# Four-layer graph network on one core: a tanh, a split and two exponentials moved on ScalarE, one product's low part on VectorE

## Chip, cores and metric

One core of a Trainium2 chip runs the whole program. The metric is the time of one execution on the device in microseconds (us).

## What is computed

64 graphs of 128 nodes with 256 features pass through four layers, each as `x = x + layer(relu(layernorm(x)))`, all with one 0/1 adjacency matrix `adj`. The third layer, a gated recurrence of three steps, and the second, attention, are the ones that the change touches:

```python
h = relu(layernorm(x)); x = x + gat(h, adj)
h = relu(layernorm(x)); x = x + attention(h, adj)     # 8 heads
    q, k, v = h @ Wq + bq, h @ Wk + bk, h @ Wv + bv
    attn = softmax(q k^T / sqrt(32) + (1 - adj) * -1e9)
    out  = (attn v) @ Wo + bo
h = relu(layernorm(x)); x = x + gated(h, adj)
    for _ in range(3):
        a = adj @ h                                   # in and out matrices are both adj
        z = sigmoid([a, a] w3 + h u3 + b)
        r = sigmoid([a, a] w4 + h u3 + b)
        h = (1 - z) * h + z * tanh([a, a] w5 + (r * h) u5 + b)
h = relu(layernorm(x)); x = x + (adj @ h) @ W + bias
```

## The kernel before, in words

The graphs are taken in 16 groups of 4, so a group is a tile of 128 partitions by 512 columns for each half of the features (`CHUNKS` is 2, index c). Every product is made of fp16 halves: a value is split into a high part (ScalarE casts or adds the bias, functions with `_high`) and a low part (the value less its high part, functions with `_low`, on VectorE or GpSimd), and `product` (line 61) adds high times high, high times low and low times high in PSUM.

`graph_layers` runs the first three layers as one software pipeline (`pipeline`, lines 412 to 420): a body with index g works on the recurrence of groups g and g - 1, on the attention of group g + 2 and on the projections of group g + 3, on the first layer of groups g + 5 and g + 6. Bodies -6 to -1 fill the pipeline (`fill`), body 0 is the first full one, bodies 2 to 7 are three rounds of a loop of two bodies, and the last ones run with ever fewer stages. `conv_layer` follows. There is no planner: each engine's order of work is the order in which its `body` function calls the helpers, semaphores join the engines, and each engine works strictly in its order.

A body has three slots of one recurrence step each: slot 0 is step 1 of group g - 1, slot 1 step 0 of group g, slot 2 step 2 of group g - 1. In `body` of each engine `step` is the slot's own step and `before` the step of the slot ahead of it, whose second half (candidate, new state) is finished while the next begins. On TensorE (PE, `body` at line 1640) a slot is: `neighbours` (adj times h into `a_ps`), `gate_from_h`, in slots 0 and 2 a graph's scores (`score_graph`), `gates_from_a` (reset gate, then update gate, both in `gate_ps`), side work, `candidate` (w5 and u5 products into `a_ps` again), side work. The points that matter:

- `neighbours` writes `a_ps`, which still holds the candidate's sum of the step before, so each half waits until ScalarE's tanh of that half has read it (`new_ready`, line 1468).
- `score_graph(now, 3)`, in slot 2, waits until VectorE has made k's low part of the group in front, since k's sum lies in the same PSUM banks (`side_ps`) (`k_lo`, line 1528).
- `gates_from_a` waits for the sums' low part (`a_low`, semaphore `a_lo`), and the update gate's product for ScalarE's tanh of the reset gate (`r_ready`, line 1492).

After ScalarE (ACT) has the tanh of the candidate (`candidate`, line 1172), GpSimd (POOL) takes the difference to h (`change`, line 935), VectorE (DVE) makes the new h (`renew`, lines 712 and 716), ACT its high part (`h_high`, line 1182), POOL its low part (`h_low`, line 940), and a DMA of SyncE (SP) turns it for a later slot. For attention, `exponential(x, h)` (line 1218) makes four exponentials of 128 columns each, of graph x and half h of its heads, `prob_high` (line 1227) the high part, `prob_low` (line 985, POOL) the low part, and a DMA turns them. `fresh_split` (line 1148) is the cast of the first layer's normalised rows. `project_high` (line 1206) and `project_low` (line 765) split q and k.

Of the kernel before, what the change touches and what calls it, by code (L numbers as in the profile page):

```python
# [147 lines left out]
def graph_layers(nc, sem, dram, k):  # L148

    with ExitStack() as ctx:  # L150
# [164 lines left out]
        k_hi = sem("att_k_hi")  # L315
# [226 lines left out]
        def _(dve):  # L542
# [219 lines left out]
            def project_low(at, hi, lo, dst, bias):  # L762
                for c in range(CHUNKS):
                    dve.wait_ge(hi, at.index * CHUNKS + c + 1)
                    dve.scalar_tensor_tensor(dst[at.parity][:, LO, c, :], front_of(at)[:, c, :], bias[:, c:c + 1],
                                             dst[at.parity][:, HI, c, :], ALU.add, ALU.subtract).then_inc(lo, 1)
# [67 lines left out]
            def body(now):  # L834
                if now.filling:
                    return fill(now)
                step, before = now.steps[0], now.before[0]
                if now.mid:
                    edge_max(now.mid)
                if now.now:  # L840
                    v_low(now.now)
                if step:
                    a_low(step)
                if before:
                    renew(before)
                if now.scored(0):
                    mask(now.scored(0), 0)
                    mask(now.scored(0), 1)
                if step:
                    reset(step)  # L850
                if now.ended:
                    finish(now.ended)
                others(now, 0)
                if now.start:
                    rows_low(gru, now.start, streams[now.g.parity].rows)
                if now.mid:
                    wh_low(now.mid)
                if now.mid:
                    edge_mask(now.mid)
                renorm(now, 0)  # L860
                if now.fresh:
                    fresh_stats(now.fresh)
                if now.scored(1):
                    mask(now.scored(1), 0)

                step, before = now.steps[1], now.before[1]
                if step:
                    a_low(step)
                if now.scored(1):
                    mask(now.scored(1), 1)  # L870
                if before:
                    renew(before)
                others(now, 1)
                if now.front:
                    project_low(now.front, q_hi, q_lo, qT, k.bias_q)
                if step:
                    reset(step)
                renorm(now, 1)
                if now.scored(2):
                    mask(now.scored(2), 0)  # L880
                    mask(now.scored(2), 1)
                others(now, 2)
                if now.mid:
                    edge_total(now.mid)

                step, before = now.steps[2], now.before[2]
                if step:
                    a_low(step)
                if now.front:
                    project_low(now.front, k_hi, k_lo, kT, k.bias_k)  # L890
                if before:
                    renew(before)
                renorm(now, 2)
                if now.scored(3):
                    mask(now.scored(3), 0)
                    mask(now.scored(3), 1)
                if now.norm:
                    normal_stats(now.norm)
                if step:
                    reset(step)  # L900
                others(now, 3)
                if now.mid:
                    layer_out(now.mid)
                renorm(now, 3)
                if now.late:
                    moments(gru, now.late)
                if now.norm:
                    rows_low(att, now.norm, att_rows)
# [185 lines left out]
        def _(act):  # L1094
# [95 lines left out]
            def rh_high(step):  # L1190
                for c in range(CHUNKS):
                    act.wait_ge(rh_full, step.n * CHUNKS + c + 1)
                    act.copy(rh[:, HI, c, :], r[:, c, :]).then_inc(rh_hi, 1)  # L1193
# [118 lines left out]
            def body(now):  # L1312
                if now.filling:
                    return fill(now)
                step, before = now.steps[0], now.before[0]
                if before:
                    candidate(before)
                if now.mid:
                    edge_leaky(now.mid)
                if now.now:  # L1320
                    v_high(now.now)
                if step:
                    a_high(step)
                if now.scored_last():
                    prob_high(now.scored_last())
                if now.mixed_last():
                    mixed_high(now.mixed_last())
                if step:
                    reset(step)
                if now.start:  # L1330
                    act.wait_ge(att.rows_lo, (now.norm.index if now.norm else GROUPS) * CHUNKS)
                    normalise(gru, now.start)
                if step:
                    rh_high(step)
                if now.start:
                    if now.vacated:
                        act.wait_ge(a_ready, (now.vacated.n + 1) * CHUNKS)
                    rows_high(gru, now.start, streams[now.g.parity].rows)
                if now.mid:
                    wh_high(now.mid)  # L1340
                if now.scored(0):
                    exponential(now.scored(0), 0)
                if step:
                    update(step)
                if now.scored(0):
                    exponential(now.scored(0), 1)
                if now.mixing(0):
                    mixed_high(now.mixing(0))

                step, before = now.steps[1], now.before[1]  # L1350
                if before:
                    candidate(before)
                if step:
                    a_high(step)
                if now.scored(0):
                    prob_high(now.scored(0))
                if now.scored(1):
                    exponential(now.scored(1), 0)
                if before:
                    h_high(before)  # L1360
                if now.front:
                    project_high(now.front, q_ready, q_hi, qT, k.bias_q)
                if now.mixing(1):
                    mixed_high(now.mixing(1))
                if step:
                    reset(step)
                if now.scored(1):
                    exponential(now.scored(1), 1)
                if step:
                    rh_high(step)  # L1370
                if now.mid:
                    edge_exponential(now.mid)
                    edge_high(now.mid)
                if now.scored(1):
                    prob_high(now.scored(1))
                if now.fresh:
                    fresh(now)
                if step:
                    update(step)
                if now.fresh:  # L1380
                    fresh_split(now)
                if now.scored(2):
                    exponential(now.scored(2), 0)
                    exponential(now.scored(2), 1)

                step, before = now.steps[2], now.before[2]
                if before:
                    candidate(before)
                if now.mixing(2):
                    mixed_high(now.mixing(2))  # L1390
                if now.front:
                    project_high(now.front, k_ready, k_hi, kT, k.bias_k)
                if step:
                    a_high(step)
                if now.scored(2):
                    prob_high(now.scored(2))
                if before:
                    h_high(before)
                if step:
                    reset(step)  # L1400
                    rh_high(step)
                if now.scored(3):
                    exponential(now.scored(3), 0)
                if step:
                    update(step)
                if now.scored(3):
                    exponential(now.scored(3), 1)
                if now.mid:
                    layer_exp(now.mid)
                if now.norm:  # L1410
                    normal_rows(now)
# [491 lines left out]
```

## Time and profile before

| | |
|---|---|
| runs, median (lowest to highest) | 1364.0 us (1364.0 to 1365.33), 3 runs |
| the profiled execution | 1362.64 us |
| its span, first to last instruction | 1360.9 us |
| TensorE matmul busy | 1164.8 us, 86% of the span |
| ScalarE busy | 936.7 us, 69% |
| VectorE busy | 930.7 us, 68% |
| GpSimd busy | 874.4 us, 64% |
| mean granted TensorE clock | 0.957 of full speed |

The profiled execution lies 1.36 us below the median. Filling the pipeline takes about the first 230 us, the layers' full pipeline runs to about 1250 us, and the last layer follows. A busy share over the whole span mixes these stages. In the timelines a row is one instruction or several alike in a row; "[0.69 <-ACT mid_new L1172]" says that the engine sat idle for 0.69 us before the row and what ended it. An instruction's end and the next one's start may overlap by some 0.1 us.

### The profile page before, as it was taken

The numbers are of one execution on the slowest core, as the hardware profiler recorded it, in microseconds if no ns is written. First come the engines' busy times: TensorE is split into PE (matmuls) and PEld (weight loads), VectorE is DVE, ScalarE is ACT, GpSimd is POOL, SyncE is SP. The second block draws the span as 40 slices with busy tenths as digits, with TensorE's granted clock in tenths as the row PEclk, the third lists the DMA queues.
The fourth block names the chain that finished last, engine by engine and source line by source line (L and its number), as shares of the span: only waits on it lengthen the run. The fifth ranks groups of instructions, "written<-read, shape, count | busy, mean of one in ns | idle before, by whom it ended". The sixth has DMA issues, their size and how long they took to land. (4 is left out here: it accounts for less than half of the span.)

```text
span 1360.9 us, 29772 instructions
## 1 busy us (share of the span) xinstructions
PE 1164.8 (86%) x10214; PEld 687.0 (50%) x10214; DVE 930.7 (68%) x2743; ACT 936.7 (69%) x1931; POOL 874.4 (64%) x843
## 2 busy tenths in 40 slices
PE   2466676999999999999999999999999999975676
PEld 1333344555555546454646464655555555432565
DVE  6766765769585768676868686777674764533897
ACT  3557767777777677777878787877676764442574
POOL 2534547577777677767777777767576666442785
PEclk9777788999999999999999999999999999997899
DMA  6334644253536453654455343444334441100123
GB/s 199 75 65 90 117 78 98 60 112 69 110 71 109 73 109 71 109 72 91 89 83 94 73 92 68 97 77 76 71 71 85 68 91 43 32 16 16 47 92 108
DMA packets 372625, 111.14 MB, mean 82 GB/s; under 512 B 352128, under 2 KB 372352, under 8 KB 372480
## 3 DMA queue, kind: packets, MB, share of 16 engines
q1 hardware_dynamic: 372480, 109.29, 40.8%
q8 instruction: 81, 1.33, 0.4%
q14 instruction: 64, 0.52, 0.1%
HBM read 12.79 MB, written 8.39 MB: 16 GB/s over the span
## 5 line engine op out<-in xcount | busy, mean ns | idle before, releaser
L61 PE MATMUL mid_gate_ps<-mid_aT,w_split 128*128 128x512 f16 x1152 | 259.4, 379 | 6.9 <-ACT mid_r L1187 6.9
L61 PEld LDWEIGHTS mid_gate_ps<-mid_aT,w_split 128*128 128x128 f16 x1152 | 109.2, 98 | 143.0 <-ACT mid_r L1187 15.2
L985 POOL TENSOR_TENSOR mid_prob<-mid_score,mid_prob 128x512 f16<-128x512 f32 x128 | 167.6, 1330 | 11.6 <-ACT mid_prob L1227 11.6
L946 POOL TENSOR_TENSOR mid_rh<-mid_r,mid_rh 128x512 f16<-128x512 f32 x96 | 109.7, 1165 | 97.4 <-ACT mid_rh L1193 97.4
L935 POOL TENSOR_TENSOR mid_new<-mid_new,mid_h 128x512 f32<-128x512 f32 x96 | 121.4, 1283 | 68.7 <-ACT mid_new L1172 68.5
L1218 ACT ACTIVATE mid_score<-mid_score,mid_row_min 128x128 f32<-128x128 f32 x512 | 160.4, 392 | 7.5 <-DVE mid_row_min L735 7.5
L735 DVE CUSTOM_DVE_ANT_0 mid_score<-mid_side_ps,mask_bias 128x128 f32<-128x128 f32 x512 | 113.6, 283 | 34.4 <-issue 16.8
L61 PE MATMUL mid_a_ps<-mid_aT,w_split 128*128 128x512 f16 x576 | 132.4, 379 | 3.8 <-DVE x_res L724 3.8
L61 PE MATMUL mid_gate_ps<-mid_hT,w_split 128*128 128x512 f16 x576 | 133.5, 382 | 0.0
L61 PE MATMUL mid_a_ps<-mid_rh,w_split 128*128 128x512 f16 x576 | 132.3, 379 | 1.1 <-POOL mid_rh L946 0.8
L940 POOL TENSOR_TENSOR mid_hT<-mid_h,mid_hT 128x512 f16<-128x512 f32 x64 | 72.8, 1158 | 88.4 <-ACT mid_hT L1182 88.4
L697 DVE TENSOR_TENSOR mid_aT<-mid_a_ps,mid_aT 128x512 f16<-128x512 f32 x96 | 63.7, 687 | 84.1 <-ACT mid_aT L1177 84.1
L1187 ACT ACTIVATE mid_r<-mid_gate_ps,bias_r 128x512 f32<-128x512 f32 x96 | 64.3, 685 | 65.7 <-PE mid_gate_ps L61 64.6
L991 POOL TENSOR_TENSOR mid_mixed_split<-mid_mixed,mid_mixed_split 128x256 f16<-128x256 f32 x64 | 49.2, 769 | 88.6 <-ACT mid_mixed_split L1234 88.6
L712 DVE SCALAR_TENSOR_TENSOR mid_new<-mid_z,mid_new 128x512 f32<-128x512 f32 x96 | 91.4, 990 | 16.1 <-POOL mid_new L935 16.1
L1193 ACT CAST mid_rh<-mid_r 128x512 f16<-128x512 f32 x96 | 57.0, 615 | 58.0 <-DVE mid_r L704 57.9
L704 DVE SCALAR_TENSOR_TENSOR mid_r<-mid_r,mid_h 128x512 f32<-128x512 f32 x96 | 80.2, 862 | 23.7 <-ACT mid_r L1187 23.7
L754 DVE TENSOR_TENSOR x_res<-x_res,mid_side_ps 128x256 f32<-128x256 f32 (+1 forms) x64 | 26.5, 415 | 99.6 <-PE mid_side_ps L61 99.6
L61 PE MATMUL mid_a_ps<-adjT,mid_rows 128*128 128x128 f16 x1152 | 75.4, 222 | 22.2 <-DMA mid_rows<-mid_hT 10.9
L1182 ACT CAST mid_hT<-mid_h 128x512 f16<-128x512 f32 x64 | 39.2, 618 | 79.8 <-DVE mid_h L716 79.8
L61 PEld LDWEIGHTS mid_a_ps<-mid_rh,w_split 128*128 128x128 f16 x576 | 55.5, 98 | 71.8 <-POOL mid_rh L946 6.4
L1172 ACT ACTIVATE mid_new<-mid_a_ps,bias_h 128x512 f32<-128x512 f32 x96 | 62.2, 683 | 41.8 <-PE mid_a_ps L61 36.9
(165 smaller groups left out, 2653.2 us busy)
## 6 DMA issues: line engine op xcount, KB each, us to landing
x_res<-in_x SPq DMA_DIRECT2D x16, 512.0 KB, 4.3
out<-x_res SPq DMA_DIRECT2D x16, 512.0 KB, 2.9
setup_raw<-in_weights SPq DMA_DIRECT2D x1, 2304.0 KB, 12.5
setup_raw<-in_weights SPq DMA_DIRECT2D x1, 1024.0 KB, 6.7
mid_probT<-mid_prob SPq DMA_TRANSPOSE x64, 4.5
mid_mixedT<-mid_mixed_split SPq DMA_TRANSPOSE x64, 2.6
setup_rows<-in_rows SPq DMA_DIRECT2D x1, 512.0 KB, 5.1
mid_rows<-mid_hT SPq DMA_TRANSPOSE x32, 4.2
```

The source lines that it names most:

```text
L61: last = pe.matmul(out, stationary(a, c), moving(b, c), start=start and c == 0 and n == 0, stop=stop and c == chunks - 1 and n == len(PART ...
L697: dve.tensor_tensor(aT[:, LO, c, :], a_ps[:, c, :], aT[:, HI, c, :], ALU.subtract).then_inc(a_lo, 1)
L704: dve.scalar_tensor_tensor(r[:, c, :], r[:, c, :], 1.0, step.st.h[:, c, :], ALU.add, ALU.mult).then_inc(rh_full, 1)
L712: dve.scalar_tensor_tensor(new[:, c, :], z[:, c, :], 1.0, new[:, c, :], ALU.add, ALU.mult).then_inc(gated_ready, 1)
L735: last = dve.tensor_tensor_reduce(score[x.parity][:, 4 * h + i, :], side_ps[:, i, nodes(h)], k.mask_bias[:, 0, :], -scale, FAR, ALU.add, A ...
L935: pool.tensor_tensor(new[:, c, :], new[:, c, :], step.st.h[:, c, :], ALU.subtract).then_inc(change_ready, 1)
L940: pool.tensor_tensor(step.st.hT[:, LO, c, :], step.st.h[:, c, :], step.st.hT[:, HI, c, :], ALU.subtract).then_inc(h_lo, 1)
L946: pool.tensor_tensor(rh[:, LO, c, :], r[:, c, :], rh[:, HI, c, :], ALU.subtract).then_inc(rh_lo, 1)
L985: pool.tensor_tensor(prob[x.parity][:, LO, heads(h), :], score[x.parity][:, heads(h), :], prob[x.parity][:, HI, heads(h), :], ALU.subtract ...
L1172: act.activation(new[:, c, :], a_ps[:, c, :], ACT.Tanh, bias=k.bias_h[:, c:c + 1]).then_inc(new_ready, 1)
L1187: act.activation(r[:, c, :], gate_ps[:, c, :], ACT.Tanh, scale=0.5, bias=k.bias_r[:, c:c + 1]).then_inc(r_ready, 1)
L1218: last = act.activation(score[x.parity][:, i, :], score[x.parity][:, i, :], ACT.Exp, scale=-1.0, bias=row_min[:, x.parity, i:i + 1])
```

## The change

All of it lies in the order of calls. On ACT, in slot 2's part of a body, `candidate(before)` (the candidate's tanh of slot 1's step) is called directly behind `update(step)` of slot 1, ahead of `fresh_split` and of the exponentials of the body's graph 2; these are taken apart, half 0 ahead of the mixed rows' high part, half 1 behind `a_high`; and `prob_high` of graph 2 stands behind the reset gate's `rh_high`. On DVE, k's low part (`project_low`) stands ahead of the sums' (`a_low`). No instruction is added or taken out, and PE, POOL and SP keep their order.

```diff
--- before.py
+++ after.py
@@ -884,10 +884,10 @@
                     edge_total(now.mid)
 
                 step, before = now.steps[2], now.before[2]
+                if now.front:
+                    project_low(now.front, k_hi, k_lo, kT, k.bias_k)
                 if step:
                     a_low(step)
-                if now.front:
-                    project_low(now.front, k_hi, k_lo, kT, k.bias_k)
                 if before:
                     renew(before)
                 renorm(now, 2)
@@ -1377,15 +1377,14 @@
                     fresh(now)
                 if step:
                     update(step)
+
+                step, before = now.steps[2], now.before[2]
+                if before:
+                    candidate(before)
                 if now.fresh:
                     fresh_split(now)
                 if now.scored(2):
                     exponential(now.scored(2), 0)
-                    exponential(now.scored(2), 1)
-
-                step, before = now.steps[2], now.before[2]
-                if before:
-                    candidate(before)
                 if now.mixing(2):
                     mixed_high(now.mixing(2))
                 if now.front:
@@ -1393,12 +1392,14 @@
                 if step:
                     a_high(step)
                 if now.scored(2):
-                    prob_high(now.scored(2))
+                    exponential(now.scored(2), 1)
                 if before:
                     h_high(before)
                 if step:
                     reset(step)
                     rh_high(step)
+                if now.scored(2):
+                    prob_high(now.scored(2))
                 if now.scored(3):
                     exponential(now.scored(3), 0)
                 if step:
```

ACT, from slot 1's update gate (`mid_z`) to slot 2's reset gate and what follows it, in the kernel before. In the names, `mid_att_rows` is the fresh split, `mid_score` the exponentials, `mid_new` the candidate's tanh, `mid_mixed_split` the mixed rows' high part, `mid_kT` k's, `mid_aT` the sums', `mid_prob` the probabilities' and `mid_hT` the state's high part, and `mid_rh` that of r times h:

```order
L1200 ACTIVATE mid_z<-mid_gate_ps,bias_z 128x512 x2
L1148 CAST mid_att_rows<-mid_full 128x1024
L1218 ACTIVATE mid_score<-mid_score,mid_row_min 128x128 x8
L1172 ACTIVATE mid_new<-mid_a_ps,bias_h 128x512 x2
L1234 CAST mid_mixed_split<-mid_mixed 128x256
L1206 ACTIVATE mid_kT<-mid_side_ps,bias_k 128x512 x2
L1177 CAST mid_aT<-mid_a_ps 128x512 x2
L1227 CAST mid_prob<-mid_score 128x512 x2
L1182 CAST mid_hT<-mid_h 128x512 x2
L1187 ACTIVATE mid_r<-mid_gate_ps,bias_r 128x512 x2
L1193 CAST mid_rh<-mid_r 128x512 x2
```

and in the changed one:

```order
L1200 ACTIVATE mid_z<-mid_gate_ps,bias_z 128x512 x2
L1172 ACTIVATE mid_new<-mid_a_ps,bias_h 128x512 x2
L1148 CAST mid_att_rows<-mid_full 128x1024
L1218 ACTIVATE mid_score<-mid_score,mid_row_min 128x128 x4
L1234 CAST mid_mixed_split<-mid_mixed 128x256
L1206 ACTIVATE mid_kT<-mid_side_ps,bias_k 128x512 x2
L1177 CAST mid_aT<-mid_a_ps 128x512 x2
L1218 ACTIVATE mid_score<-mid_score,mid_row_min 128x128 x4
L1182 CAST mid_hT<-mid_h 128x512 x2
L1187 ACTIVATE mid_r<-mid_gate_ps,bias_r 128x512 x2
L1193 CAST mid_rh<-mid_r 128x512 x2
L1227 CAST mid_prob<-mid_score 128x512 x2
```

The tanh has moved up past nine instructions (one cast, eight exponentials), four exponentials have moved down past the sums' high part, and the two casts of the probabilities from ahead of the state's high part to behind that of r times h.

DVE, from the first layer's reciprocal of row sums in slot 1 to slot 2's new state (`mid_new` and `mid_h` are the two halves of `renew`), before:

```order
L666 RECIPROCAL mid_gat_inv<-mid_gat_row_sum 128x4
L697 TENSOR_TENSOR mid_aT<-mid_a_ps,mid_aT 128x512 x2
L765 SCALAR_TENSOR_TENSOR mid_kT<-mid_side_ps,bias_k,mid_kT 128x512 x2
L712 SCALAR_TENSOR_TENSOR mid_new<-mid_z,mid_new 128x512 x2
L716 SCALAR_TENSOR_TENSOR mid_h<-mid_new,mid_h 128x512 x2
```

and in the changed kernel:

```order
L666 RECIPROCAL mid_gat_inv<-mid_gat_row_sum 128x4
L765 SCALAR_TENSOR_TENSOR mid_kT<-mid_side_ps,bias_k,mid_kT 128x512 x2
L697 TENSOR_TENSOR mid_aT<-mid_a_ps,mid_aT 128x512 x2
L712 SCALAR_TENSOR_TENSOR mid_new<-mid_z,mid_new 128x512 x2
L716 SCALAR_TENSOR_TENSOR mid_h<-mid_new,mid_h 128x512 x2
```

The two instructions of k's low part and the two of the sums' low part have changed places.

## Rows read from the trace of the kernel before

**Rows 1.** Windows of 100 us. Columns: stretch, length, busy us (instructions) of PE, PEld, DVE, ACT, POOL; clock; DMA; GB/s

```profile
600.00:700.00 100.00, 96.22 (x874) 55.31 (x875) 72.72 (x230) 80.80 (x174) 73.14 (x68) 1.00 0.45 81
```

**Rows 2.** PE's waits, 270 to 900 us. Columns: who <- for whom: us in total, times, longest

```profile
PE mid_side_ps L1540 <- DVE mid_kT L765: 8.2, 9, 1.0
PE mid_a_ps L61 <- ACT mid_new L1172: 6.6, 7, 2.4
PE mid_gate_ps L61 <- ACT mid_r L1187: 3.9, 9, 0.4
...
PE mid_side_ps L61 <- DMA mid_probT<-mid_prob: 3.0, 3, 1.1
```

**Rows 3.** PE's timeline from slot 1 of one body on. Columns: start, us, instruction [idle <- releaser]

```profile
625.73 2.75 PE L61 MATMUL mid_a_ps<-mid_rh,w_split 128*128 128x512 f16 x12
...
629.61 2.75 PE L61 MATMUL mid_side_ps<-mid_att_hT,w_split 128*128 128x512 f16 x12
633.05 1.51 PE L61 MATMUL mid_a_ps<-adjT,mid_rows 128*128 128x128 f16 x24 [0.69 <-ACT mid_new L1172]
...
638.19 0.51 PE L1540 MATMUL mid_side_ps<-mid_kT,mid_qT 32*128 32x128 f16 x24 [1.03 <-DVE mid_kT L765]
...
657.65 1.50 PE L61 MATMUL mid_a_ps<-adjT,mid_rows 128*128 128x128 f16 x24
...
668.79 0.76 PE L61 MATMUL mid_side_ps<-mid_v,mid_probT 128*128 128x33 f16 x24 [0.43 <-DVE mid_row_min L735]
```

**Rows 4.** PE's timeline elsewhere: body 0, and the start of a loop round

```profile
220.60 0.51 PE L1540 MATMUL mid_side_ps<-mid_kT,mid_qT 32*128 32x128 f16 x24 [3.55 <-DVE mid_kT L765]
...
588.31 1.51 PE L61 MATMUL mid_a_ps<-adjT,mid_rows 128*128 128x128 f16 x24 [2.43 <-ACT mid_new L1172]
```

**Rows 5.** ACT's timeline, the same body, slot 1 to the next body's start

```profile
627.91 1.24 ACT L1200 ACTIVATE mid_z<-mid_gate_ps,bias_z 128x512 f32<-128x512 f32 x2
629.05 1.03 ACT L1148 CAST mid_att_rows<-mid_full 128x1024 f16<-128x1024 f32 x1
629.98 2.44 ACT L1218 ACTIVATE mid_score<-mid_score,mid_row_min 128x128 f32<-128x128 f32 x8
632.33 1.24 ACT L1172 ACTIVATE mid_new<-mid_a_ps,bias_h 128x512 f32<-128x512 f32 x2
...
633.76 1.26 ACT L1206 ACTIVATE mid_kT<-mid_side_ps,bias_k 128x512 f16<-128x512 f32 x2
634.92 1.06 ACT L1177 CAST mid_aT<-mid_a_ps 128x512 f16<-128x512 f32 x2
...
639.97 1.22 ACT L1182 CAST mid_hT<-mid_h 128x512 f16<-128x512 f32 x2 [2.95 <-DVE mid_h L716]
...
645.61 1.22 ACT L1193 CAST mid_rh<-mid_r 128x512 f16<-128x512 f32 x2 [3.25 <-DVE mid_r L704]
...
650.86 1.06 ACT L1163 ACTIVATE mid_gat_y<-mid_gat_y 128x1024 f32<-128x1024 f32 x1 [0.52 <-DVE x_res L686]
...
656.10 1.26 ACT L1172 ACTIVATE mid_new<-mid_a_ps,bias_h 128x512 f32<-128x512 f32 x2
```

**Rows 6.** DVE's timeline, slot 2, and slot 0 of the next body

```profile
635.53 1.29 DVE L697 TENSOR_TENSOR mid_aT<-mid_a_ps,mid_aT 128x512 f16<-128x512 f32 x2 [3.52 <-ACT mid_aT L1177]
636.74 1.40 DVE L765 SCALAR_TENSOR_TENSOR mid_kT<-mid_side_ps,bias_k,mid_kT 128x512 f16<-128x512 f32 x2
638.05 1.28 DVE L712 SCALAR_TENSOR_TENSOR mid_new<-mid_z,mid_new 128x512 f32<-128x512 f32 x2
...
660.88 3.34 DVE L712 SCALAR_TENSOR_TENSOR mid_new<-mid_z,mid_new 128x512 f32<-128x512 f32 x2
```

**Rows 7.** POOL's timeline, slot 2, and slot 0 of the next body

```profile
633.08 2.50 POOL L935 TENSOR_TENSOR mid_new<-mid_new,mid_h 128x512 f32<-128x512 f32 x2 [3.79 <-ACT mid_new L1172]
...
640.66 2.28 POOL L940 TENSOR_TENSOR mid_hT<-mid_h,mid_hT 128x512 f16<-128x512 f32 x2 [4.46 <-ACT mid_hT L1182]
...
659.74 2.36 POOL L969 TENSOR_TENSOR x_res<-x_res,mid_gat_y 128x1024 f32 x1
```

## Prediction

> **What bounds the kernel now.** I read the windows of 100 us first. In the full pipeline PE is busy 96.2 of 100 us at a granted clock of 1.00, its upper level of 2.4 GHz, while ACT has 80.8, POOL 73.1 and DVE 72.7 [rows 1]. So PE is the bound, and a change of order can only win PE's few idle microseconds. Second, the list of PE's waits says which they are [rows 2]: over 630 us and nine bodies 8.2 us for k's low part, 6.6 us for the candidate's tanh, 3.9 us for the reset gate's tanh, 3.0 us for a transposed probability tile. Third, PE's timeline of one body puts them in order of time [rows 3]: in slot 2 `neighbours` starts 0.69 us late behind the tanh, the scores 1.03 us late behind k's low part, the update gate's product, in between, 0.43 us late behind the reset tanh (3.9 us in nine waits) [rows 2]; slot 0 of the next body then starts without a wait, and 0.43 us are lost there to VectorE's masks. One of the tanh waits, 2.43 us, stands at the start of a loop round in slot 0 [rows 4], where nothing is moved; 6.6 - 2.43 = 4.2 us are the tanh waits of slot 2.
>
> Last, ACT's timeline says why the tanh is late [rows 5]. PE has the first half of the candidate's sum halfway through the product that begins at 625.73, at about 627.1 [rows 3]. ACT comes out of the update gate at 629.05, but goes on to the fresh split (0.93 us to the next start) and eight exponentials (2.35), and starts the tanh only at 632.33. With its first half done at about 633.0, PE starts at 633.05.
>
> **Part 1, ACT's order: the body around 633.** The tanh now starts at 629.05, when its sum has been there for 1.9 us, and its first half is done at 629.7. PE needs it at 629.61 + 2.75 = 632.36: a wait of 0.69 gone, 2.6 us to spare. Behind the tanh ACT does the pair of tanhs (1.14), the split (0.93), four exponentials (1.2), the mixed rows' high part (0.29, from 633.47 to 633.76), all from the pitches in [rows 5]: k's high part starts at 632.6 instead of 633.76, and k's sum (632.36) is ready. It ends at 633.8, and the sums' high part takes until 634.7. Then four exponentials until 635.9. They cost nothing, since ACT idled 2.95 us ahead of `h_high` [rows 5]; without that cover they would delay the new state by up to 1.2 us.
>
> **Part 2, DVE's order.** k's low part no longer waits behind the sums'. With its first high half at 632.6 + 0.68 = 633.3 and a pair of 1.31 (636.74 to 638.05) it ends at 634.6. PE needs it after `neighbours` and `gate_from_h`, which took 638.19 - 1.03 - 633.05 = 4.11 us: 632.36 + 4.11 = 636.5. The 1.03 us are gone with 1.9 to spare. The sums' low part follows, 634.6 + 1.2 = 635.9, needed at 636.9, 1.0 to spare: the new position puts nothing on the path. `renew` then starts at 635.9 instead of 638.05 [rows 6], 2.1 us earlier; its input, POOL's difference, follows the tanh (633.08 before, about 629.8 now) [rows 7] and is long done. State, reset tanh and POOL's low parts move up by the same 2.1 us, PE's gate product by about 1.7, so the reset wait of 0.43 shrinks to about 0.1.
>
> **Part 3, the probabilities' split.** Two casts, about 1.0 us as the sums' pair takes, move behind `rh_high`, ahead of which ACT idled 3.25 us [rows 5] that they no longer use. From there on ACT is only 2.1 - 1.0 = 1.1 us earlier than before, or 1.6 if the 0.52 us that it idled ahead of the first layer's output, at 650.86 [rows 5], absorb its part. So slot 2's own tanh starts at 654.5 instead of 656.10, done at 655.2; PE, 2.0 us ahead, wants it at 657.65 - 2.0 = 655.65. It fits, by 0.4 us. In slot 0 DVE follows ACT (1.6 earlier) while PE is 2.0 earlier, so the masks' wait of 0.43 can grow by up to 0.45 a body.
>
> Here a price is unknown. In slot 0 the first pair of `renew` took 3.34 us beside POOL's work, where in slot 2, with POOL idle from about 636.2 to 640.66, it took 1.28 [rows 6, 7]: 2.06 us are lost beside POOL. POOL gets 0.5 us further ahead of DVE there, so between 0 and 0.5 us of that loss goes. The growth of the masks' wait is thus between 0 and 0.45 a body, and I take 0.25, the middle, as the rows favour neither end.
>
> The Trainium skill, "SBUF — State Buffer", section "Who interferes with whom", has it that of a VectorE instruction with two inputs in SBUF and a GpSimd one that reads SBUF the first to start holds the shared ports for its whole length, and the other stands still. By that rule all of the 0.5 us would come back, and the sum below would be 17.3 instead of 15.0.
>
> **The sum.** Nine bodies [rows 2]: tanh waits 4.2; k's waits 8.2; reset waits 0.3 x 9 = 2.7; less the masks' 0.25 x 9 = 2.3. Body 0, where k's wait is 3.55 us [rows 4], has k's high part earlier by one group of exponentials, 1.2. The three bodies behind 900 us that still have k: 0.3 each, 1.0. Together 4.2 + 8.2 + 2.7 - 2.3 + 1.2 + 1.0 = 15.0 us. The profiled execution's 1362.64 becomes 1347.6; it lies 1.36 below the median of 1364.0, so I forecast 1349.0 for the median.
>
> **The rivals.**
> A, the forecast: the waits go and stay gone. All cover is visible in the same body, in every step over 0.4 us.
> B, slot 0 takes part of it back. If the 0.5 us of idle do not absorb, the tanh is done at 655.7, PE waits 0.1, and the masks' wait grows by 2.0 - 1.05 = 0.95: 1.05 a body too little, (2.0 - 1.05) x 9 = 8.6 us with little else: 1355.4. For it: ACT is 81% busy and cannot catch up. Against it: in slot 0 ACT waits for PE's reset sum in any case.
> C, nothing moves: the ring of state, transposes and probabilities bounds, and PE, once earlier, waits for a DMA. In three of nine bodies it does so already, 3.0 us in all [rows 2]. Against it: those rows also show the other six without. 1363 to 1364.
> D, slower: slot 2's tanh becomes the bound. Four exponentials and two casts, 2.2 us, now lie between `a_high` and it. If `renew` did not come earlier (POOL's difference or k's high part late), nothing would pay for them: done at 656.8 + 2.2 = 659.0 against PE's 657.65, 1.35 us a body where there was no wait, over twelve bodies 16, less the up to 12.4 of the removed waits: about 1368. It decides from the point where `renew` gains under 1.0 us; I expect 2.1.
> E, slower by the ports: the moved `renew` of slot 2 falls beside POOL and pays 2.06 for its first pair, as in slot 0: 18.5 us in nine bodies, against 15.0, 1367.5. It needs POOL to have work with large tiles between 635.9 and the state's split; the mixed rows' low part comes before, the state's after [rows 7]. The skill's page above would name this the same lock.
> That the change does not do what it says is ruled out by the order of instructions, which shows the calls moved.
>
> **How the numbers follow.** A 0.62, B 0.22, C 0.07, D 0.05, E 0.04. About 0.2%, 2.7 us, is what a measurement of this kernel can tell from no change. Faster by more: A and nearly all of B, 0.82; within it: C and B's tail, 0.09; slower: D and E, 0.09. The range: A's bounds are 4.5 us less (masks at no growth, all of the 0.43) and some 5 more, 1343 to 1354; to leave out no more than 2 in 10 it must take in most of B, to 1360. Low end 1343.
>
> **What would show it.** Right: in slot 2 of the full bodies no wait of PE for k's low part and none for the tanh; `renew` 2 us nearer to the update gate's tanh; the reset wait under 0.3; a masks' wait of 0.4 to 0.9 in slot 0. PE's busy share in the windows rises from 96 to about 98 of 100. Wrong: a wait of PE at the start of slot 0 for `mid_new` in ordinary bodies (B, D); a growing wait for the transposes (C); `renew` in slot 2 above 1.5 us a pair (E); or ACT standing behind the update gate for the candidate's sum, which I put at zero.

## Result: 1340.45 us, 24.8 us less, and the profile after

| | before | changed |
|---|---|---|
| median (lowest to highest), 6 runs each | 1365.28 us (1364.0 to 1366.04) | 1340.45 us (1338.64 to 1342.9) |
| ratio, 95% interval | | 0.9822 (0.9809 to 0.9836) |
| profiled execution, its span | 1362.64, 1360.9 us | 1342.9, 1341.1 us |

The direction was forecast and its mechanism too, but 15 us were forecast and 24.8 measured: 1340.45 lies below the range's low end of 1343. Of the 24.8 us 1.3 are the kernel before, whose median was 1364.0 when the forecast was made. First the stretch that answers to [rows 1], in the columns of that group:

```profile
600.00:700.00 100.00, 98.11 (x881) 55.36 (x870) 74.22 (x240) 79.67 (x169) 77.69 (x72) 1.00 0.48 90
```

PE is busy 98.1 of 100 us instead of 96.2, at the same clock. PE's waits in the same stretch of work as [rows 2]:

```profile
PE mid_a_ps L61 <- ACT mid_new L1172: 4.3, 2, 2.2
PE mid_side_ps L61 <- DVE mid_row_min L735: 3.2, 6, 0.7
PE mid_side_ps L61 <- DMA mid_probT<-mid_prob: 3.0, 3, 1.1
PE mid_gate_ps L61 <- ACT mid_r L1187: 0.7, 3, 0.2
...
```

The 8.2 us for k's low part are gone. Of the 6.6 for the tanh two waits are left, both at the start of a loop round; the reset gate's have fallen from 3.9 to 0.7, while the masks' wait and the three waits for a transposed tile stand. PE's timeline of the body that answers to [rows 3]; its columns are as there:

```profile
620.15 2.75 PE L61 MATMUL mid_side_ps<-mid_att_hT,w_split 128*128 128x512 f16 x12
622.74 1.50 PE L61 MATMUL mid_a_ps<-adjT,mid_rows 128*128 128x128 f16 x24
624.08 2.75 PE L61 MATMUL mid_gate_ps<-mid_hT,w_split 128*128 128x512 f16 x12
626.77 0.51 PE L1541 MATMUL mid_side_ps<-mid_kT,mid_qT 32*128 32x128 f16 x24
...
630.20 2.76 PE L61 MATMUL mid_gate_ps<-mid_aT,w_split 128*128 128x512 f16 x12 [0.22 <-ACT mid_r L1187]
...
646.02 1.50 PE L61 MATMUL mid_a_ps<-adjT,mid_rows 128*128 128x128 f16 x24
...
657.28 0.76 PE L61 MATMUL mid_side_ps<-mid_v,mid_probT 128*128 128x33 f16 x24 [0.57 <-DVE mid_row_min L735]
...
666.94 1.51 PE L61 MATMUL mid_a_ps<-adjT,mid_rows 128*128 128x128 f16 x24
```

`neighbours` of slot 2 starts at 622.74 without a wait, and the scores start at 626.77 without one. The reset wait is 0.22, the masks' 0.57 instead of 0.43. ACT and DVE, answering to [rows 5, 6]:

```profile
619.62 1.25 ACT L1172 ACTIVATE mid_new<-mid_a_ps,bias_h 128x512 f32<-128x512 f32 x2
620.76 1.05 ACT L1148 CAST mid_att_rows<-mid_full 128x1024 f16<-128x1024 f32 x1
621.69 1.29 ACT L1218 ACTIVATE mid_score<-mid_score,mid_row_min 128x128 f32<-128x128 f32 x4
...
623.17 1.27 ACT L1206 ACTIVATE mid_kT<-mid_side_ps,bias_k 128x512 f16<-128x512 f32 x2
624.32 1.07 ACT L1177 CAST mid_aT<-mid_a_ps 128x512 f16<-128x512 f32 x2
625.26 1.30 ACT L1218 ACTIVATE mid_score<-mid_score,mid_row_min 128x128 f32<-128x128 f32 x4
628.34 1.22 ACT L1182 CAST mid_hT<-mid_h 128x512 f16<-128x512 f32 x2 [1.77 <-DVE mid_h L716]
...
633.98 1.22 ACT L1193 CAST mid_rh<-mid_r 128x512 f16<-128x512 f32 x2 [3.25 <-DVE mid_r L704]
635.11 1.14 ACT L1227 CAST mid_prob<-mid_score 128x512 f16<-128x512 f32 x2
...
639.63 1.05 ACT L1163 ACTIVATE mid_gat_y<-mid_gat_y 128x1024 f32<-128x1024 f32 x1
...
644.87 1.26 ACT L1172 ACTIVATE mid_new<-mid_a_ps,bias_h 128x512 f32<-128x512 f32 x2
```

```profile
623.90 1.41 DVE L765 SCALAR_TENSOR_TENSOR mid_kT<-mid_side_ps,bias_k,mid_kT 128x512 f16<-128x512 f32 x2 [1.34 <-ACT mid_kT L1206]
625.22 1.28 DVE L697 TENSOR_TENSOR mid_aT<-mid_a_ps,mid_aT 128x512 f16<-128x512 f32 x2
626.42 1.28 DVE L712 SCALAR_TENSOR_TENSOR mid_new<-mid_z,mid_new 128x512 f32<-128x512 f32 x2
...
649.65 3.07 DVE L712 SCALAR_TENSOR_TENSOR mid_new<-mid_z,mid_new 128x512 f32<-128x512 f32 x2
```

Measured from the start of slot 2's `neighbours`, `renew` comes 626.42 - 622.74 = 3.68 us later, where it was 638.05 - 633.05 = 5.00 [rows 3, 6]. The forecast put it at 635.9 against 632.36, 3.54. ACT idles 1.77 us ahead of the state's high part, and the tanh at the body's end has its first half done at 645.56, 0.46 ahead of PE's 646.02; 0.4 was forecast.

How much time each part of a body lost can be read from the starts of `neighbours`, one a slot. The first row below is slot 1 of the changed kernel, the two others are the slots 1 ahead of and behind [rows 3] in the trace of before:

```profile
600.19 1.51 PE L61 MATMUL mid_a_ps<-adjT,mid_rows 128*128 128x128 f16 x24
...
609.62 1.51 PE L61 MATMUL mid_a_ps<-adjT,mid_rows 128*128 128x128 f16 x24
...
678.45 1.51 PE L61 MATMUL mid_a_ps<-adjT,mid_rows 128*128 128x128 f16 x24
```

From slot 1 to slot 2 it takes 622.74 - 600.19 = 22.55 us in the changed kernel and took 633.05 - 609.62 = 23.43 before, 0.88 more, though its row says 0.69 [rows 3]. From slot 2 to slot 0 the two took 24.60 and 23.28 us, 1.32 less, from slot 0 to slot 1 20.80 and 20.92. The sums of such differences against the trace of before, in us (the first three columns hold bodies 1 to 9, each kernel has one trace, and the variants are those of the experiments below):

| kernel | slot 1 to 2 | slot 2 to 0 | slot 0 to 1 | bodies 10 to 12 |
|---|---|---|---|---|
| changed | -5.2 | -13.5 | -0.2 | -2.6 |
| changed, again | -4.9 | -13.1 | -0.1 | -2.6 |
| VectorE's order only | -0.5 | -8.8 | +0.6 | -2.6 |
| ScalarE's order only | -5.1 | -3.0 | +2.5 | +0.1 |
| tanh only | -5.0 | +5.6 | +0.1 | 0.0 |
| tanh and VectorE's order | -5.3 | -3.7 | +0.5 | -2.5 |
| exponentials only | -5.1 | -3.6 | +0.6 | 0.0 |
| exponentials and VectorE's order | -5.5 | -13.3 | -1.4 | -2.6 |
| changed, written out | -8.9 | -16.5 | -1.1 | -1.3 |
| the same, split put back | -8.9 | -16.5 | -2.2 | -3.2 |
| the same, masks first as well | -8.9 | -16.6 | -5.7 | -6.4 |

The third column is the least certain. Single bodies at the start of a loop round differ there by up to 1 us between two traces of the changed kernel, and where body 0 ran 3 us shorter (changed again, ScalarE's order only), the slot behind it took 1.0 to 1.2 us more.

### The profile page after: what moved, and what is told of

Its sections match the earlier page's. It is cut to its first block and busy times, and to the rows that moved or that the text cites. A ratio compares the mean times of both kernels' runs of the same rounds, so it can differ in the third digit from the quotient of the medians.

```text
span 1341.1 us, 29772 instructions
## 1 busy us (share of the span) xinstructions
PE 1164.1 (87%) x10214; PEld 689.6 (51%) x10214; DVE 924.4 (69%) x2743; ACT 939.1 (70%) x1931; POOL 875.6 (65%) x843
## 3 DMA queue, kind: packets, MB, share of 16 engines
q8 instruction: 81, 1.33, 0.4%
## 5 line engine op out<-in xcount | busy, mean ns | idle before, releaser
L712 DVE SCALAR_TENSOR_TENSOR mid_new<-mid_z,mid_new 128x512 f32<-128x512 f32 x96 | 88.0, 955 | 15.7 <-POOL mid_new L935 15.6
L61 PE MATMUL mid_a_ps<-adjT,mid_rows 128*128 128x128 f16 x1152 | 76.1, 223 | 18.4 <-DMA mid_rows<-mid_hT 10.9
L61 PEld LDWEIGHTS mid_a_ps<-mid_aT,w_split 128*128 128x128 f16 x576 | 54.7, 98 | 63.8 <-DVE x_res L724 4.0
## 6 DMA issues: line engine op xcount, KB each, us to landing
setup_raw<-in_weights SPq DMA_DIRECT2D x1, 2304.0 KB, 13.5
```

The lines of the kernel that those rows point to most:

```text
L61: last = pe.matmul(out, stationary(a, c), moving(b, c), start=start and c == 0 and n == 0, stop=stop and c == chunks - 1 and n == len(PART ...
L712: dve.scalar_tensor_tensor(new[:, c, :], z[:, c, :], 1.0, new[:, c, :], ALU.add, ALU.mult).then_inc(gated_ready, 1)
```

## Experiments

Medians are of 5 to 6 runs (12 for the tanh alone). The experiments were made in three groups of four, and each is compared with the kernel before of its own group: 1363.67 us for the first four, 1364.31 for the next four (tanh and VectorE's order, tanh put back, split put back, loop written out), 1363.7 for the last four. Ratios are the safer comparison between groups.

**VectorE's order alone.**

```diff
-                if step:
-                    a_low(step)
                 if now.front:
                     project_low(now.front, k_hi, k_lo, kT, k.bias_k)
+                if step:
+                    a_low(step)
```

> Only DVE's order is changed (k's low part ahead of the sums'), ACT as before. Theory W (each wait is priced by itself, the two parts add up): k's high part comes no earlier (ACT at 633.8 to 634.9 in the body around 633), k's low part ends at about 635.7 instead of 638.1, against PE's need at 637.2, so the k wait goes entirely, 1.1 us a body; the tanh wait stays; the sums' low part ends at about 637.3, so the gates start on time or 0.1 late. About 10 us less than before. Rival (the order of DVE does nothing without ACT's): under 3 us less.

Measured 1352.19 us, 11.5 less (ratio 0.9914, 0.99 to 0.9929): theory W. The ordinary bodies lose 1.03 to 1.06 us from slot 2 to slot 0, the three at a round's end 0.73 to 0.92; no wait for k's low part is left between 270 and 900 us, and the tanh wait stays.

**ScalarE's order alone.** The changed kernel with `a_low` put back ahead of `project_low`.

> Only ACT's order is changed, DVE's as before. Theory W: the tanh wait goes (5.2 us over nine bodies); k's low part stands behind the sums' and ends 1.2 us later than in the changed kernel, at 0.1 to 0.7 us before or after PE's need, so most of the k wait goes as well: some 12 to 16 us less than before, that is 4 to 10 us above the changed kernel. Rival (all comes from ACT, DVE's exchange is idle): within 2 us of the changed kernel.

Measured 1355.68 us, 8.0 less (0.9937, 0.9921 to 0.9953). The direction is W's, the size is missed: 12 to 16 were expected, since most of k's wait was to go. Half of it is still there, and the reset wait at its full 3.9:

```profile
PE mid_side_ps L1541 <- DVE mid_kT L765: 4.1, 6, 0.8
PE mid_gate_ps L61 <- ACT mid_r L1187: 3.9, 9, 0.4
```

**The tanh alone.**

```diff
                 if step:
                     update(step)
+
+                step, before = now.steps[2], now.before[2]
+                if before:
+                    candidate(before)
                 if now.fresh:
                     fresh_split(now)
...
-
-                step, before = now.steps[2], now.before[2]
-                if before:
-                    candidate(before)
```

> Of the change only the tanh's new place; both exponential groups stay together ahead of the mixed rows' high part, the probabilities' split stays ahead of the state's, DVE as before. Theory W: the tanh wait goes (5 us), k's high part is no earlier than before, so the k wait stays and grows by what PE is earlier (0.9 us a body) since k's chain hangs on ACT: nearly nothing gained, 0 to 4 us less than before. Rival (the tanh frees PE and that is what counts): 5 us or more less.

Measured 1365.64 us, 12 runs: ratio 1.0008 (0.9999 to 1.0018), nothing gained. The trace shows where the 5.0 us went that slot 1 to 2 gave:

```profile
PE mid_side_ps L1540 <- DVE mid_kT L765: 13.3, 9, 1.9
```

```profile
635.32 1.50 PE L61 MATMUL mid_a_ps<-adjT,mid_rows 128*128 128x128 f16 x24
...
641.33 0.51 PE L1540 MATMUL mid_side_ps<-mid_kT,mid_qT 32*128 32x128 f16 x24 [1.92 <-DVE mid_kT L765]
```

PE came 0.9 us earlier and waited that much longer for k's low part, 1.92 instead of 1.03. So the tanh's wait, counted in the list of waits beside the others, was worth nothing by itself.

**The changed kernel again.**

> The changed kernel unchanged, a second sample against a fresh sample of the kernel before, to see which part of the difference of 24.8 us between the medians is the spread of executions: the two profiled executions differ by 19.8 us of span only. Theory S (executions of one kernel spread by 4 us, and the profiled ones lie at opposite ends): medians of the two differ by 22 to 26 us, and this profile's span lies 1 to 5 us below 1341.1. Rival (the profiler's execution costs the changed kernel 4 us): the profiled time is again 3 us or more above the median.

Measured 1340.57 us against 1363.67, 23.1 less (0.9827, 0.9812 to 0.9843), span of the profiled execution 1338.9: theory S. The 17 runs of the kernel before spread from 1362.07 to 1367.65, and the spread goes with the granted clock: the four with a mean of 0.957 took 1362.07 to 1363.02 us, the four with 0.951 or 0.952 took 1365.31 to 1367.65. The traces show two places of it. Body 0's slot 1 starts 2.7 us later in the trace of the tanh alone than in that of before, though the two orders are alike until there. And from there to body 1 the changed kernel was 0.1 us shorter than before in its first trace and 3.0 in this one: PE waited 3.73 us for the first layer's transposed tile in the first and 2.58 in this one, and the six matmuls behind the wait took 2.67 against 1.46 us, in a stretch (225 to 240 us) with a mean granted clock of 0.71 against 0.80, between its two levels.

**The tanh and VectorE's order, exponentials together.** The edits of the first and the third experiment.

> The tanh's new place and DVE's new order, but both exponential groups ahead of k's high part and the probabilities' split in its old place. Theory W (the chain through k's and the sums' high parts decides, and only a group of exponentials less ahead of them shortens it): k's high part starts at the same time as before, the sums' low part ends 0.1 to 0.2 us late, renew starts only 1.0 us earlier, and the reset gate's wait grows by what PE gained: about what VectorE's order gave alone, 10 to 13 us less than before, 10 to 12 above the changed kernel. Rival T (the tanh's place is worth its 5 us as soon as VectorE's order is right): 16 to 18 us less.

Measured 1352.89 us, 11.4 less (0.9915, 0.9901 to 0.9928), no better than VectorE's order alone: W, and the strongest case against T. The trace shows both links that were forecast, the sums' low part late and the reset wait grown to 0.88:

```profile
627.43 1.50 PE L61 MATMUL mid_a_ps<-adjT,mid_rows 128*128 128x128 f16 x24
...
631.45 0.51 PE L1540 MATMUL mid_side_ps<-mid_kT,mid_qT 32*128 32x128 f16 x24
632.27 2.76 PE L61 MATMUL mid_gate_ps<-mid_aT,w_split 128*128 128x512 f16 x12 [0.30 <-DVE mid_aT L697]
635.92 2.76 PE L61 MATMUL mid_gate_ps<-mid_aT,w_split 128*128 128x512 f16 x12 [0.88 <-ACT mid_r L1187]
```

**The tanh put back** behind the fresh split and the first exponential group.

> The changed kernel with the tanh put back behind the fresh split and the first exponential group (the second group stays behind the sums' high part). Theory W: the tanh's first half is done at 631.9 in the body around 633, 0.5 us ahead of PE's 632.36, and k's high part stands where it does in the changed kernel, so nothing is lost: within 1.5 us of the changed kernel. Rival T (the tanh's place directly behind the update gate is what counts): 5 us or more above it.

Measured 1343.35 us (1340.16 to 1344.5; ratio 0.9842, 0.9825 to 0.9858), 2.8 above the repeat's 1340.57 (1339.67 to 1343.06) in another group of runs. That is more than W's 1.5, but the intervals of the two ratios overlap, and three of its five runs had a mean granted clock of 0.949 or 0.950, where the repeat's had 0.954 or 0.955. From slot 1 to 2 its trace gives -5.0 and from slot 2 to 0 -13.2, as the changed kernel's. The rival's 5 us are not there; a loss of 1 or 2 us is not ruled out.

**The probabilities' split put back** ahead of `h_high`.

> The changed kernel with the probabilities' split back ahead of the state's high part, behind the second exponential group. Theory W: ACT idled 1.77 us there in the changed kernel's trace, the pair takes 1.04, so it costs nothing in slot 2, and ACT comes 1.0 us earlier to the end of the body: within 1.5 us of the changed kernel. Rival (its new place carries part of the gain): 5 us or more above.

Measured 1339.66 us (0.9821, 0.9803 to 0.9839): W. From slot 0 to 1 seven of the bodies now take just what they took before, where the changed kernel's ordinary bodies took mostly 0.12 to 0.15 more: that small loss was the split's new place. In the medians it is too small to be told from nothing.

**The smallest cut,** with VectorE's order of the first experiment:

```diff
                 if now.scored(2):
                     exponential(now.scored(2), 0)
-                    exponential(now.scored(2), 1)
...
                 if now.scored(2):
+                    exponential(now.scored(2), 1)
                     prob_high(now.scored(2))
```

> The smallest cut of the change: only the second exponential group goes behind the sums' high part, and k's low part ahead of the sums'; tanh, fresh split and probabilities' split stand where they did in the kernel before. Theory W (these two moves are the whole change): within 1.5 us of the changed kernel's 1340.5, and in slot 0 no growth of the masks' wait. Rival (tanh or split add something that the single put-backs hid): 5 us or more above.

Measured 1341.16 us (0.9825, 0.9806 to 0.9845), as the changed kernel: W. Four exponentials moved behind `a_high` and two pairs exchanged on VectorE are the whole gain, within what these runs can tell (some 2 us).

**The exponentials alone.** The same without VectorE's exchange.

> Of the smallest cut only the exponential group; VectorE as before. Theory W: tanh wait gone (its first half at 631.9), k's wait shrinks only by what k's high part gains less what PE gains, 0.2 to 0.3 us a body, as with ACT's whole order alone: 7 to 10 us less than before. Rival (VectorE's order is needed for any gain): under 3 us less.

Measured 1354.79 us, 8.9 less (0.9932, 0.9917 to 0.9946): W. The two parts alone add up to 8.9 + 11.5 = 20.4 us, together they gave 22.5. The traces have the surplus from slot 2 to 0, -3.6 and -8.8 alone, -13.3 together.

**The loop written out.** Two waits were left where ACT idles with no releaser at a loop round's start:

```profile
440.10 1.27 ACT L1172 ACTIVATE mid_new<-mid_a_ps,bias_h 128x512 f32<-128x512 f32 x2 [1.67 <-issue]
```

```diff
-            with eng.Fori(1, (GROUPS - 8) // 2) as pairs:
-                body(Body(pairs, 0))
-                body(Body(pairs, 1))
+            for d in range(2, GROUPS - 8):
+                body(Body(0, d))
```

> The changed kernel with the three rounds of the loop written out, so that no engine jumps back. The changed kernel's trace has two waits of 2.09 and 2.17 us for the candidate's tanh, both where ACT starts a loop round and idles without a releaser. Theory: they go, 4 us less than the changed kernel. Rival (the longer code is fetched late elsewhere): no gain, or slower.

Measured 1333.86 us (0.9771, 0.9757 to 0.9784), 6.7 below the repeat of the changed kernel, more than the 4 expected. All that PE still waits for in 640 us is:

```profile
PE mid_side_ps L61 <- DVE mid_row_min L734: 3.6, 9, 0.4
```

The three waits for a transposed probability tile, which only the second body of each round had, are gone as well; they had not been in the forecast, and from slot 1 to 2 they are the further 3.7 us (-8.9 against -5.2). That these waits come from the loop is shown. By which mechanism is open: the edit takes away the jump back and also turns the addresses that each engine works out from the loop's counter into constants, and the two were not told apart.

**Written out, with the split put back.**

> The changed kernel with the loop written out and the probabilities' split back in its old place. Theory: the two add up; with the split back the masks' wait in slot 0 shrinks by 0.13 us in nine bodies, so 1 us below the written-out kernel's 1333.9: 1332 to 1334.

Measured 1331.38 us (0.9763, 0.975 to 0.9775), 2.5 below the written-out kernel, which was measured in another group; by the ratios it is 1.1, and their intervals overlap. That fits the 1 us expected and does not show it.

**Masks ahead of `renew` in slot 0,** on top of that:

```diff
-                if before:
-                    renew(before)
                 if now.scored(0):
                     mask(now.scored(0), 0)
                     mask(now.scored(0), 1)
+                if before:
+                    renew(before)
```

> As the run before, and in slot 0 VectorE takes both masks ahead of renew. Theory (PE waits 0.4 us a body for the masks, because renew's four instructions take 5.8 us beside POOL's work where they take 2.6 alone): the wait goes, and renew, started 1.7 us later, meets less of POOL's work and ends at most 0.6 us later, in time for PE's transposes: 3 to 6 us less than the run before. Rival (the state is needed first: PE's transposes, the reset gate's product with h and the state's split come late): slower, by up to 1.7 us a body or 15 us.

Measured 1323.81 us (0.9703, 0.9688 to 0.9718), 7.6 less than the run before, more than the 3 to 6 expected, and the fastest of the study: 3% below the kernel before. 3.5 us of it lie from slot 0 to 1 (-5.7 against -2.2), where the masks' wait was, and 3.2 in bodies 10 to 12 (-6.4 against -3.2), which I had not counted. In slot 0 the two pairs of `renew` took 3.07 and 2.71 us in the changed kernel; now:

```profile
641.92 1.91 DVE L711 SCALAR_TENSOR_TENSOR mid_new<-mid_z,mid_new 128x512 f32<-128x512 f32 x2
643.76 1.28 DVE L715 SCALAR_TENSOR_TENSOR mid_h<-mid_new,mid_h 128x512 f32<-128x512 f32 x2
```

```profile
600.00:700.00 100.00, 99.59 (x885) 57.09 (x884) 70.02 (x228) 82.69 (x176) 77.86 (x74) 1.00 0.56 98
```

Started 2.8 us later after slot 0's `neighbours` (635.50 here) they take 1.91 and 1.28: the first pair still meets the end of POOL's work (until 643.3), the second meets none. PE has no masks' wait left, and is busy 99.6 of 100 us.

## Where the prediction was right and where it failed

- **Bound, place and cause of the waits: right.** PE waited for ACT's queue, and the forecast's timetable for the changed body held to 0.2 us at `renew` and to 0.1 at the last tanh. The cover was there: 1.77 us of idle time are left ahead of the state's high part. The signs named for A all came: no wait for k's low part or, in ordinary bodies, for the tanh, a reset wait of 0.22, a masks' wait of 0.57, PE busy 98.1 of 100, and `renew` 7.94 us behind the update gate's tanh (618.48 to 626.42) instead of 10.14. What failed is the sizing of the terms.
- **Term "tanh waits 4.2 us": mis-sized, 5.2.** It was summed from the idle times in the rows. Those start at the modelled end of the matmul before, which lies past the point where the next could have started: k's product is shown with 2.75 us, and in the changed kernel the next row starts 2.59 after it (620.15 to 622.74). So each such wait is worth 0.16 to 0.19 more than its row says.
- **Terms "k's waits 8.2" and "reset waits 2.7", together 10.9: measured 13.5.** In an ordinary body the idle 1.03 was worth 1.11 (5.14 us from `neighbours` to the scores [rows 3], 4.03 now), and the reset wait gave 0.22 instead of 0.3; that makes 1.33 a body. The rest of the excess lies in bodies 3, 5, 7 and 9 (1.5 to 2.0 each). In these the reset wait went wholly, and by the starts it was worth 0.6, not 0.43: in body 7 it is 5.79 us from the reset gate's product to what follows both gates before, 5.19 after. The three that stand at a loop round's end gave a further 0.2 each ahead of the product with r times h (2.78 before, 2.59 after, in body 7), where no row shows a wait.
- **Term "masks' growth 2.3 us": measured 0.2 less than before, in all.** Ordinary bodies show a growth of 0.12 to 0.15, 0.57 against 0.43 in the rows, and others lost waits, partly by the spread of the third column. DVE did fall behind PE by 0.40 us, as forecast: the first pair of `renew` started 660.88 - 649.65 = 11.23 us earlier, PE's `neighbours` 11.63. But I gave POOL a lead of 0.5 us more over `renew` and let half of it come back. POOL's `x_res` row started 11.50 us earlier (659.74 [rows 7], 648.24 in the changed kernel), so the lead grew by 0.27 only, and all of it came back: the pair took 3.07 us instead of 3.34 [rows 6]. 0.40 - 0.27 = 0.13 is the growth measured. By the rule of the Trainium skill, "SBUF — State Buffer", section "Who interferes with whom", which was cited in the forecast, the whole lead comes back, and these rows agree with it. With the lead put at 0.5 it gave a growth of 0 and 17.3 us, still short of the result.
- **Term "three later bodies 1.0": measured 2.6.** I took one wait for all. In each of them the reset wait is gone, 0.43 by its row and 0.6 by the starts, the scores follow `neighbours` by 4.03 us instead of 4.22, though no row shows a wait there, and in body 11 PE's wait for POOL's low part of r times h fell from 0.77 to 0.27 us. A longer tanh wait at body 11's start, 2.11 for 1.37, took some back. VectorE's order alone gives the whole 2.6, so it comes with the earlier `renew`, which I had priced there at its reset wait only.
- **Term "body 0, 1.2": open.** k's wait there fell as forecast, from 3.55 us [rows 4] to 2.38. In the first trace of the changed kernel the wait for a transposed tile of the first layer grew from 2.86 to 3.73, and the body gained 0.1; in the second that wait was 2.58, and the body gained 3.0.
- **The sum 15.0 and the range: failed.** The four terms ahead of body 0's account for 5.2 + 13.5 + 0.2 + 2.6 = 21.5 us of pipeline where 4.2 + 10.9 - 2.3 + 1.0 = 13.8 were forecast: 1.0 short by the tanh, 2.6 by k's and the reset waits, 2.5 by the masks, 1.6 by the later bodies, all four of one sign. The rest of the way to 24.8 is spread of executions: the changed kernel's profiled one reached body 0 1.4 us later and was 19.7 shorter in all; that of before lay 2.6 us below the median of its six runs (granted clock 0.957), the changed one's 2.5 above its own (0.951). The second trace is 22.0 shorter. The low end of 1343 allowed for 6 us more than the sum. The two reasons given for it, no growth of the masks' wait and all of the 0.43, add up to 2.3 + 0.13 x 9 = 3.5, not to 4.5, and neither is a doubt about the size of the waits themselves.
- **The rivals:** B, C, D and E did not come; no wait for `mid_new` in ordinary bodies, the transposes' waits at 3.0 as before, `renew` in slot 2 at 1.28 a pair. B's price was muddled: by its own words 2.0 - 0.95 = 1.05 us a body are left, 9.4 in nine bodies and not 8.6.
- **Which part did it: told too evenly.** Part 1 spoke of the tanh as a gain of its own. By itself it gained nothing, and with VectorE's order nothing more than that order. Nor did it have to stand where the change put it: with one group of exponentials behind `a_high` its wait was gone from its old place too (-5.1 and -5.5 in the table). The single group of exponentials that no longer stands ahead of k's and the sums' high parts made the difference.

## To carry to other kernels

A wait in a list of waits is worth its time only if nothing behind it waits for the same engine's queue: here 5.0 us of waits went, and 5.6 came back at the next one. Move the chain, not the instruction that ends the wait. To price a wait, compare the starts of two matmuls with and without it, since idle time is counted from a modelled end; and where several terms are taken at the cautious end, widen the range on that side. Before two traces are compared, look at their mean granted clocks: executions of the kernel before at 0.951 or 0.952 and at 0.957 were some 4 us apart.

## What the runs showed of the hardware that I had not expected

- A loop of two long bodies cost this kernel 6.7 us in three rounds: ACT idled 1.6 to 3.3 us without a releaser at the start of the second and third round, and in the second body of each round PE waited about 1 us for a transpose that came in time once the loop was written out.
- Part of that price can be the clock: in the changed kernel's first trace PE idled 2.09 us at the second round's start, the stretch 440 to 450 us had a mean granted clock of 0.83, between its two levels, and the 24 matmuls of `neighbours` took 2.74 us instead of 1.50. In the second trace the same stretch had 1.00.
- Two VectorE instructions of 0.64 us each (1.28 the pair) took 3.07 us beside GpSimd work and 1.91 when started 2.8 us later. With GpSimd 0.27 us further ahead they took 0.27 us less.
